# Attention pooling over user clicks on Trainium2: the PE sums of two 32-user blocks issued in two groups of 25 matmuls, one pair apart

## The chip, the cores and the metric

The kernel runs on the 8 cores of one Trainium2 chip. The batch of 4096 users is cut into 512 for each core; the cores do not talk to each other. The metric is device time in microseconds of the slowest core. Engines: PE is TensorE, DVE is VectorE, ACT is ScalarE, POOL is GpSimd, SP is SyncE (it only issues DMAs here).

## The reference

For each user there are 200 click vectors of 64 numbers and one news vector. A small network gives each click a weight, the weighted clicks are summed, and a second network makes a score of the sum and the news:

```python
emb = concatenate([user_click, news - user_click, news], axis=-1)
h = relu(bn(emb) @ att_W1 + att_b1)        # 192 -> 128
h = relu(h @ att_W2 + att_b2)              # 128 -> 64
ai = sigmoid(h @ att_W3 + att_b3)          # 64 -> 1
user = sum(ai * user_click, axis=1)        # over the 200 clicks
x = concatenate([user, news], axis=-1)     # then 128 -> 200 -> 80 -> 1, sigmoid
```

All is float32. The change concerns only the line `user = sum(...)`, and of that only two of the seven blocks of users.

## The kernel before

**Tiling.** Four users make a quad, two quads a pair. The 512 users of a core are 64 pairs (NP), cut into seven blocks: three of 128 users (numbers 0 to 2) and four of 32 users (3 to 6, eight quads or four pairs each). A core holds the attention weights of a block in `att`; in a 32-user block the 200 clicks of a user are spread over four groups of partitions, 50 in each.

**The loop.** PE, ACT and DVE each run the same loop over steps m = 0 to 66 and meet through semaphores. PE's step m (L520 to L537) is: `second` of pair m - 2 (layer 2, L463) in two halves, between and behind them `first` of the quads 2m and 2m + 1 (layer 1, L443), and in some steps `third` (layer 3, L492). ACT and DVE share the ReLUs: DVE takes the odd layer-2 outputs (L659) and half of the layer-1 outputs (L648), ACT the others (L350, L362). `second` at L459 waits for DVE's previous L659, as the odd layer-2 output has one bank. The layer-3 matmuls are held back and come four pairs at a time: those of block 3 in step 54, of block 4 in step 58, of block 5 in step 62. The step after them, ACT makes the weights of the block with a sigmoid (L371).

**The sums.** For the blocks of 128 users DVE does the weighted sums itself (`weigh`, L636), four or five of them at the end of each step. For the blocks of 32 users PE does it. POOL first makes a mask times weights (`picked`, L322) in two picks (PICKS = 2), each for 25 of the 50 click positions (TOK_MM = 25), into a ring of four. Then `sum_up(s)` on PE (L506 to L518) issues 50 matmuls of 64 columns (L516; two records each in the profile): pick 0 has the first 25, pick 1 the last 25. They accumulate in a stretch of bank ps_z that nothing else uses (block 5: in ps_x). ACT copies the result out (`users_out`, L342), one step after the sum.

**What sets the order.** All engines run their instructions in program order. `sum_up_at` (L110) places a block's sum three steps after its thirds: block 3 in step 57, block 4 in step 61, block 5 in step 65. Block 6 is summed in the tail, after the first part of the second network (L571). Two waits stand at the head of `sum_up` (clicks loaded, the bank stretch copied out by ACT), one ahead of each pick's matmuls (`pick_done`), and the last matmul raises `user_mm`, which lets ACT copy and POOL reuse the ring.

In the rows below a step on PE is seen as L463 x8, L443 x8, L463 x8, L443 x16 records, then L492 or L516 where the step has them; weight loads are PEld. Step 56 begins at 206.04 us on core 3.

Of the kernel before, what the change touches and what calls it, by code (L numbers as in the profile page):

```python
# [62 lines left out]
def attention_head(nc, clicks_T, clicks_d, clicks_t, news_q, news_n, att_params, din_params, out, dims):  # L63
# [24 lines left out]
    BY_PE = [s for s in range(NB) if BLOCK_USERS[s] <= USERS_MM]  # L88
# [7 lines left out]
    PICKS = TP[BY_PE[0]] // TOK_MM  # L96
# [6 lines left out]
    for j in range(NP):  # L103
        if j < NP - THIRD_EVERY:
            m = (j // THIRD_EVERY + 1) * THIRD_EVERY + L2_LAG
        else:
            m = j + L2_LAG + 1
        thirds_at[m].append(j)
    third_ends = [max(m for m in range(STEPS_M) if any(block_of[2 * j] == s for j in thirds_at[m])) for s in range(NB)]
    sum_up_at = {s: min(third_ends[s] + 3, STEPS_M - 1) for s in BY_PE}  # L110
# [4 lines left out]
    m = 0  # L115
    for s in BY_DVE:
        m = max(m, third_ends[s] + 1)
# [27 lines left out]
    with ExitStack() as ctx:  # L145
# [6 lines left out]
        def sem(name):  # L152
            return ctx.enter_context(nc.semaphore(name))
# [57 lines left out]
        pe_loaded = [sem(f"pe_loaded{i}") for i in range(len(BY_PE))]  # L211
# [18 lines left out]
        user_mm, user_out = sem("user_mm"), sem("user_out")  # L230
# [6 lines left out]
        def wait(eng, sem_, n):  # L237

            if n > 0:
                eng.wait_ge(sem_, n)  # L240
# [13 lines left out]
        def sums_by_pe(s):  # L254

            return (ps_x[:, 3, 0:D] if s == BY_PE[-2] else ps_z[:, SUM_AT:SUM_AT + D])
# [9 lines left out]
        def pick_number(s, i):  # L266

            return BY_PE.index(s) * PICKS + i
# [141 lines left out]
        def _(pe):  # L410
# [6 lines left out]
            for j, w in enumerate((w1a, w1b, w1c)):  # L417
                mm = pe.matmul(ps_z[:, 0:1], w[D:P, :], bn_b[D:P, j:j + 1], start=(j == 0), stop=(j == 2))
# [6 lines left out]
            def first(n, users):  # L425

                if n == 0 and users[0] == 0:
                    pe.wait_ge(wu_ready, 1)
                u = n // UNIT
                if users[0] == 0:  # L430
                    if u == 0:
                        pe.wait_ge(x_first[n], 16)
                    elif n % UNIT == 0:
                        pe.wait_ge(x_loaded[u % X_RING], 16 * (u // X_RING + (u % X_RING > 0)))

                    wait(pe, h1_dve_done, n - 1)
                    wait(pe, h1_act_done, n - 1)
                cols = slice(users[0] * T, (users[-1] + 1) * T)
                at = (n % UNIT) * TOK
                for h in range(2):  # L440
                    lanes = slice(h * D, (h + 1) * D)
                    for f in (slice(0, F2), slice(F2, F1)):
                        mm = pe.matmul(x_bank(n, h)[f, cols], wu[lanes, f],  # L443
                                       xT[lanes, u % X_RING, at + cols.start:at + cols.stop], start=True, stop=True)
                if users[-1] == 1:
                    mm.then_inc(l1_done, 1)

            def second(j, step):

                if step == 0:  # L450
                    pe.wait_ge(h1_dve_done, 2 * j + 2)
                    pe.wait_ge(h1_act_done, 2 * j + 2)
                    wait(pe, h2_act_done, j - 1)
                else:

                    pe.wait_ge(l2_half, j + 1)
                for i in (0, 1) if step == 0 else (1, 0):
                    if step == 0 and i == 1:
                        wait(pe, h2_dve_done, j)  # L459
                    f = i if step == 0 else 1 - i  # L460
                    rows = slice(f * F2, (f + 1) * F2)
                    for h in range(2):
                        mm = pe.matmul(ps_y[h * F2:(h + 1) * F2, y_bank(j, i), 0:TOK], w2[rows, :],  # L463
                                       h1[rows, (2 * j + i) % H1_RING, h * TOK:(h + 1) * TOK],
                                       start=(step == 0), stop=(step == 1))
                    if step == 1:
                        mm.then_inc(l2_odd if i else l2_even, 1)
                if step == 0:
                    mm.then_inc(l2_half, 1)

            def third(j):

                n = 2 * j
                pe.wait_ge(h2_act_done, j + 1)
                pe.wait_ge(h2_dve_done, j + 1)
                s = block_of[n]
                if n == FIRST[s]:

                    wait(pe, att_done, s)
                    if s - 1 in BY_PE[:-2]:  # L480
                        pe.wait_ge(user_out, BY_PE.index(s - 1) + 1)

                    if s == 0:
                        pe.wait_ge(din_ready, 2)
                        pe.wait_ge(bias3_done, 1)
                users, parts, tp = BLOCK_USERS[s], PARTS[s], TP[s]
                for i in range(2):
                    for e in range(2):
                        for part in range(parts):
                            lane = lane_of(users, n + i - FIRST[s], 0, e) + part * users  # L490
                            q, at = lane // 32, lane % 32
                            mm = pe.matmul(ps_z[32 * q:32 * q + 32, 0:tp], w3_slide[:, 30 - at:62 - at],  # L492
                                           h2[:, (n + i) % H2_RING, e * T + part * tp:e * T + (part + 1) * tp],
                                           start=(at == 0), stop=(at == 30))
                mm.then_inc(l3_done, 1)
# [6 lines left out]
            for h in range(2):  # L502
                mm = pe.matmul(ps_y[h * F2:(h + 1) * F2, 1, 0:B // 2], w2, by_half[:, h], start=True, stop=True)  # L503
            mm.then_inc(g_mm, 1)

            def sum_up(s):  # L506

                i = BY_PE.index(s)
                pe.wait_ge(pe_loaded[i], 16)
                wait(pe, user_out, i - 1)  # L510
                for j in range(PICKS):
                    k = pick_number(s, j)
                    pe.wait_ge(pick_done, k + 1)
                    for t in range(j * TOK_MM, (j + 1) * TOK_MM):
                        q, at = t % 4, (t % TOK_MM) * USERS_MM
                        mm = pe.matmul(sums_by_pe(s)[32 * q:32 * q + 32, :], picked[:, k % PICK_RING, at:at + USERS_MM],  # L516
                                       x_pe[:, i, t * D:(t + 1) * D], start=(t < 4), stop=(t >= TP[s] - 4))
                mm.then_inc(user_mm, 1)  # L518

            for m in range(STEPS_M):  # L520
                j = m - L2_LAG
                if j == 0:

                    pe.wait_ge(c_done, 1)
                    pe.wait_ge(g_done, 1)
                if 0 <= j < NP:
                    second(j, 0)
                if 0 < m < NP:
                    first(2 * m, (0,))
                if 0 <= j < NP:  # L530
                    second(j, 1)
                if 0 < m < NP:
                    first(2 * m, (1,))
                if m < NP:
                    first(2 * m + 1, (0, 1))
                for j in thirds_at[m]:
                    third(j)  # L537
                for s in BY_PE[:-1]:
                    if m == sum_up_at[s]:
                        sum_up(s)  # L540
                if m == HEAD_READY:

                    pe.wait_ge(din_params_loaded, 16)
                    for h in range(2):
                        mm = pe.matmul(ps_z[0:NH, h:h + 1], wd1[:, h * NH:(h + 1) * NH], bn_b[:, 3:4], start=True, stop=True)
                    mm.then_inc(bias_mm, 1)
                    pe.wait_ge(g_lanes_done, 3)
                    for s in range(NB):
                        mm = pe.matmul(ps_z[:, 2 + s:3 + s], g_lanes[:, s, :], w3, start=True, stop=True)  # L549
                    mm.then_inc(z0_mm, 1)  # L550
# [10 lines left out]
            def layer_1(part):  # L561
                pe.wait_ge(userT_out, part + 1)
                for h in range(2):
                    pe.matmul(d1_bank(part, h), wd1s[:, h * NH:(h + 1) * NH], catT[:, HEAD_USERS[part]], start=True, stop=True  # L564
                              ).then_inc(d1_mm, 1)
# [2 lines left out]
            pe.wait_ge(news_n_loaded, 16)  # L568
            pe.wait_ge(din_ready, 2)
            layer_1(0)  # L570
            sum_up(BY_PE[-1])  # L571
            user_columns(1)
            layer_1(1)
            for part, at in enumerate(HEAD_USERS):
                for h in range(2):
                    pe.wait_ge(d1_act, 2 * part + h + 1)
                    mm = pe.matmul(ps_x[0:ND2, 2 + part, at], wd2[:, h, :], d1v[:, h, at], start=(h == 0), stop=(h == 1))  # L577
# [206 lines left out]
```

## Time and profile before

| | us |
|---|---|
| median of 3 runs | 262.24 (261.31 to 276.23) |
| the profiled execution | 264.66 |
| its span, slowest core (core 3) | 263.1 |
| spans of all cores | 257.9 to 263.1 |
| PE busy | 243.6 (93%) |
| DVE busy | 168.3 (64%) |
| ACT busy | 143.4 (55%) |
| PE, L516 (the sums), 400 records | 6.5 |
| POOL, L322 (the picks), 8 | 12.5 |

The span goes from the first to the last instruction of a core. "Busy" is time in which an engine has at least one instruction in it; matmuls are pipelined, and their ends are modelled, so durations of PE are best read from one start to the next. An idle time "<-issue" is one in which the engine waited for nothing that the profile shows.

### The profile page before, as it was taken

To read this page: it belongs to the slowest core of one execution; us is meant where nothing else is said; L and a number is where in the kernel's file an instruction comes from. 1 tells how busy PE (TensorE), PEld (TensorE's weight loads), DVE (VectorE), ACT (ScalarE), POOL (GpSimd) and SP (SyncE) were. 2 spreads that over 40 slices of the span, in tenths; PEclk is the share of its full clock that TensorE was granted. 3 is DMA by queue.
4 is the path that set the end of the run, shared out by engine and by line. 5 is a ranking of instruction groups with operands and counts; after the bars stand their busy time and mean duration, and the time that the engine had idled before them with its cause. 6 is when DMAs were issued, how large, how long until landed. Compare 5 with 4: busy or idle time off the path is not lost.

```text
span 263.1 us, 10855 instructions; the slowest of 8 cores (257.9 to 263.1 us)
## 1 busy us (share of the span) xinstructions
PE 243.6 (93%) x3918; PEld 141.9 (54%) x3918; DVE 168.3 (64%) x621; ACT 143.4 (55%) x409; POOL 12.7 (5%) x12
## 2 busy tenths in 40 slices
PE   7798999989999979999989799999999996998974
PEld 2246556555556535565545465656555665765641
DVE  2465446444448849697959488889789772876121
ACT  2254457556677636566647366666666651654332
POOL 0000000000000000000000000000000403104040
PEclk9799799999999979999999999999999998999999
DMA  6999169999997837676767848688994451000000
GB/s 132 297 336 315 61 181 328 309 339 339 320 320 240 280 110 256 244 257 244 257 247 194 310 143 270 229 261 253 277 308 149 143 196 47 2 2 4 5 2 0
DMA packets 9636, 54.02 MB, mean 205 GB/s; under 512 B 1073, under 2 KB 1713, under 8 KB 9074
## 3 DMA queue, kind: packets, MB, share of 16 engines
q1 hardware_dynamic: 9586, 53.34, 62.1%
q8 instruction: 33, 0.54, 0.8%
q14 instruction: 17, 0.14, 0.2%
HBM read 53.33 MB, written 0.00 MB: 203 GB/s over the span
## 4 chain that ended last, share of the span: by engine, by line
PE 88%; issue 5%; DVE 3%; ACT 1%; DMA 1%; DVEq 0%; ACTq 0%
PE ps_y L463 37%; PE ps_x L443 34%; PE ps_z L492 10%; PE ps_z L516 2%; DMA pa<-att_params 1%; PE ps_y L564 1%; PE ps_x L577 1%; PE ps_x L516 1%; PE ps_z L549 1%; PE ps_x L558 1%; PE ps_y L423 0%; ACT L332 0%; PE ps_y L503 0%; PE ps_y L581 0%; DVE h L648 0%
## 5 line engine op out<-in xcount | busy, mean ns | idle before, releaser
L350 ACT ACTIVATE h<-ps_x,c 128x200 f32<-128x200 f32 x256 | 91.4, 424 | 92.2 <-PE ps_x L443 91.7
L463 PE MATMUL ps_y<-h,pa 64*64 64x400 f32 x1024 | 124.9, 521 | 3.2 <-issue 1.7
L443 PE MATMUL ps_x<-xT,wu 64*64 64x200 f32 (+1 forms) x1528 | 123.7, 398 | 4.5 <-issue 4.1
L443 PEld LDWEIGHTS ps_x<-xT,wu 64*64 64x64 f32 x1528 | 69.0, 135 | 50.6 <-issue 48.3
L648 DVE TENSOR_TENSOR h<-ps_x,neg_c 128x400 f32<-128x400 f32 x128 | 71.6, 570 | 13.4 <-PE ps_x L443 12.5
L659 DVE TENSOR_TENSOR h<-ps_y,neg_g 128x400 f32<-128x400 f32 x64 | 36.8, 575 | 57.9 <-PE ps_y L463 57.9
L463 PEld LDWEIGHTS ps_y<-h,pa 64*64 64x64 f32 x1024 | 41.1, 134 | 33.8 <-issue 21.7
L636 DVE SCALAR_TENSOR_TENSOR weighted<-chunk,att 128x200 f32<-128x200 f32 x192 | 58.6, 362 | 0.1
L362 ACT ACTIVATE h<-ps_y,g 128x200 f32<-128x200 f32 x128 | 47.8, 433 | 3.2 <-PE ps_y L463 3.2
L492 PE MATMUL ps_z<-h,w_slide 128*32 128x50 f32 (+1 forms) x896 | 27.6, 264 | 2.6 <-issue 2.6
L492 PEld LDWEIGHTS ps_z<-h,w_slide 128*32 128x32 f32 x896 | 18.2, 109 | 17.7 <-issue 14.7
L322 POOL TENSOR_TENSOR picked<-pd,att 128x800 f32<-128x800 f32 x8 | 12.5, 1558 | 240.1 <-ACT att L371 239.4
L636 DVE DVE_READ_ACCUMULATOR weighted<-chunk,att 128x1 f32 x192 | 16.0, 83 | 0.0
L711 DVE SCALAR_TENSOR_TENSOR h<-h 100x480 f32<-100x480 f32 (+1 forms) x4 | 1.7, 426 | 8.0 <-ACT h L395 7.8
L414 PE MATMUL ps_x<-h 128*128 128x512 f32 x6 | 5.0, 1001 | 1.9 <-DVE wn L594 1.9
L516 PEld LDWEIGHTS ps_z<-x_pe,picked 128*32 128x32 f32 x300 | 4.5, 110 | 2.0 <-issue 2.0
L516 PE MATMUL ps_z<-x_pe,picked 128*32 128x64 f32 x300 | 4.9, 220 | 0.0
L371 ACT ACTIVATE att<-ps_z,bias 128x50 f32<-128x50 f32 (+1 forms) x7 | 2.5, 357 | 4.5 <-PE ps_z L492 4.2
L414 PEld LDWEIGHTS ps_x<-h 128*128 128x128 f32 x6 | 1.9, 330 | 3.9 <-issue 3.9
L332 ACT ACT_TABLE_LOAD x1 | 1.3, 1283 | 4.4 <-DVE bn_v L598 4.4
L564 PE MATMUL ps_y<-catT,wd1s 128*100 128x480 f32 (+1 forms) x6 | 2.2, 468 | 1.2 <-ACT catT L389 1.2
L336 ACT ACTIVATE c<-ps_y,c 128x512 f32<-128x512 f32 x1 | 0.7, 687 | 4.4 <-PE ps_y L423 4.4
(64 smaller groups left out, 36.7 us busy)
## 6 DMA issues: line engine op xcount, KB each, us to landing
xT<-clicks_T SPq DMA_DIRECT2D x31, 800.0 KB, 7.3
chunk<-clicks_d SPq DMA_DIRECT2D x24, 800.0 KB, 8.4
x_pe<-clicks_t SPq DMA_DIRECT2D x4, 1600.0 KB, 13.6
xT<-clicks_T SPq DMA_DIRECT2D x4, 200.0 KB, 6.2
pd<-din_params SPq DMA_DIRECT2D x1, 262.5 KB, 8.9
newsT<-news_q SPq DMA_DIRECT2D x1, 256.0 KB, 5.7
pa<-att_params SPq DMA_DIRECT2D x1, 234.0 KB, 3.0
catT<-news_n SPq DMA_DIRECT2D x1, 128.0 KB, 9.2
```

What stands on the lines that cost most here:

```text
L322: nc.gpsimd.tensor_tensor(picked[:, k % PICK_RING, :].rearrange("p (t u) -> p t u", u=USERS_MM), sel[USERS_MM].unsqueeze(1).to_broadcast([ ...
L350: ins = act.activation(h1[:, n % H1_RING, at:at + T], x_bank(n, 1)[:, e * T:(e + 1) * T], ACT.Relu, bias=c[:, QUAD * n + 2 + e:QUAD * n + ...
L362: ins = act.activation(h2[:, k % H2_RING, e * T:(e + 1) * T], ps_y[:, y_bank(j, 0), e * T:(e + 1) * T], ACT.Relu, bias=g[:, 2 * k + e:2 * ...
L414: pe.matmul(ps_x[:, 3, :], warm[:, 0:P], warm, start=True, stop=True)
L443: mm = pe.matmul(x_bank(n, h)[f, cols], wu[lanes, f], xT[lanes, u % X_RING, at + cols.start:at + cols.stop], start=True, stop=True)
L463: mm = pe.matmul(ps_y[h * F2:(h + 1) * F2, y_bank(j, i), 0:TOK], w2[rows, :], h1[rows, (2 * j + i) % H1_RING, h * TOK:(h + 1) * TOK], star ...
L492: mm = pe.matmul(ps_z[32 * q:32 * q + 32, 0:tp], w3_slide[:, 30 - at:62 - at], h2[:, (n + i) % H2_RING, e * T + part * tp:e * T + (part + ...
L516: mm = pe.matmul(sums_by_pe(s)[32 * q:32 * q + 32, :], picked[:, k % PICK_RING, at:at + USERS_MM], x_pe[:, i, t * D:(t + 1) * D], start=(t ...
L564: pe.matmul(d1_bank(part, h), wd1s[:, h * NH:(h + 1) * NH], catT[:, HEAD_USERS[part]], start=True, stop=True).then_inc(d1_mm, 1)
L636: dve.scalar_tensor_tensor(weighted[:, d % 2, :], chunk[:, k % CHUNK_RING, at:at + T], 1.0, att_of(s), ALU.mult, ALU.mult, accum_out=user[ ...
L648: dve.tensor_tensor(h1[:, n % H1_RING, 0:TOK].rearrange("p (e t) -> p e t", e=2), x_bank(n, 0).rearrange("p (e t) -> p e t", e=2), neg_c[: ...
L659: dve.tensor_tensor(h2[:, k % H2_RING, :].rearrange("p (e t) -> p e t", e=2), ps_y[:, 1, 0:TOK].rearrange("p (e t) -> p e t", e=2), neg_g[ ...
```

## The change

`sum_up` takes a list of picks. The two waits at its head are made only with pick 0, the increment of `user_mm` only with the last. In the loop, the blocks 3 and 4 (those under `BY_PE[-2]`, which is 5) have pick 0 summed in the step before `sum_up_at` and pick 1 in that step: steps 56 and 57, and steps 60 and 61. Block 5 has both in step 65 and block 6 both in the tail, as before. Nothing is changed on other engines.

```diff
-            def sum_up(s):
+            def sum_up(s, picks):
 
                 i = BY_PE.index(s)
-                pe.wait_ge(pe_loaded[i], 16)
-                wait(pe, user_out, i - 1)
-                for j in range(PICKS):
+                if picks[0] == 0:
+                    pe.wait_ge(pe_loaded[i], 16)
+                    wait(pe, user_out, i - 1)
+                for j in picks:
                     k = pick_number(s, j)
                     pe.wait_ge(pick_done, k + 1)
                     for t in range(j * TOK_MM, (j + 1) * TOK_MM):
                         q, at = t % 4, (t % TOK_MM) * USERS_MM
                         mm = pe.matmul(sums_by_pe(s)[32 * q:32 * q + 32, :], picked[:, k % PICK_RING, at:at + USERS_MM],
                                        x_pe[:, i, t * D:(t + 1) * D], start=(t < 4), stop=(t >= TP[s] - 4))
-                mm.then_inc(user_mm, 1)
+                if j == PICKS - 1:
+                    mm.then_inc(user_mm, 1)
...
                 for s in BY_PE[:-1]:
-                    if m == sum_up_at[s]:
-                        sum_up(s)
+                    for j in range(PICKS):
+                        if m == sum_up_at[s] - (PICKS - 1 - j if s < BY_PE[-2] else 0):
+                            sum_up(s, (j,))
...
-            sum_up(BY_PE[-1])
+            sum_up(BY_PE[-1], range(PICKS))
```

## Rows read from the trace of the kernel before

**Rows 1.** The cores: span and mean granted TensorE clock.

```profile
core 0: 257.9 us, clock 0.991
...
core 3: 263.1 us, clock 0.972
```

**Rows 2.** The page: busy time by engine, and the chain that ended last.

```profile
PE 243.6 (93%) x3918; PEld 141.9 (54%) x3918; DVE 168.3 (64%) x621; ACT 143.4 (55%) x409; POOL 12.7 (5%) x12
...
PE 88%; issue 5%; DVE 3%; ACT 1%; DMA 1%; DVEq 0%; ACTq 0%
```

**Rows 3.** Timeline of PE, core 3: start us, us, instructions merged; steps held by nobody.

```profile
155.62 0.90 PE L463 MATMUL ps_y<-h,pa 64*64 64x400 f32 x8
...
158.37 0.90 PE L463 MATMUL ps_y<-h,pa 64*64 64x400 f32 x8
...
161.27 1.98 PE L492 MATMUL ps_z<-h,w_slide 128*32 128x200 f32 x32
```

**Rows 4.** Timeline of PE, core 3: steps 57 and 58 around block 3's sum.

```profile
208.83 1.11 PE L463 MATMUL ps_y<-h,pa 64*64 64x400 f32 x8
...
211.93 1.65 PE L516 MATMUL ps_z<-x_pe,picked 128*32 128x64 f32 x100
213.50 1.03 PE L463 MATMUL ps_y<-h,pa 64*64 64x400 f32 x8
...
214.68 0.90 PE L463 MATMUL ps_y<-h,pa 64*64 64x400 f32 x8
...
216.52 1.55 PE L492 MATMUL ps_z<-h,w_slide 128*32 128x50 f32 x110
220.19 0.45 PE L492 MATMUL ps_z<-h,w_slide 128*32 128x50 f32 x18 [2.12 <-issue]
```

**Rows 5.** Timeline of DVE, core 3: its L659 of steps 56, 57 and 58.

```profile
208.33 0.57 DVE L659 TENSOR_TENSOR h<-ps_y,neg_g 128x400 f32<-128x400 f32 x1
...
211.21 0.57 DVE L659 TENSOR_TENSOR h<-ps_y,neg_g 128x400 f32<-128x400 f32 x1
...
215.68 0.57 DVE L659 TENSOR_TENSOR h<-ps_y,neg_g 128x400 f32<-128x400 f32 x1 [1.49 <-PE ps_y L463]
```

**Rows 6.** Timeline of PE, core 3: steps 61 and 62 around block 4's sum.

```profile
227.83 1.11 PE L463 MATMUL ps_y<-h,pa 64*64 64x400 f32 x8
...
230.94 1.65 PE L516 MATMUL ps_z<-x_pe,picked 128*32 128x64 f32 x100
232.51 1.22 PE L463 MATMUL ps_y<-h,pa 64*64 64x400 f32 x7
...
233.91 0.90 PE L463 MATMUL ps_y<-h,pa 64*64 64x400 f32 x8
```

**Rows 7.** Timeline of PE, core 0: the same steps as in the group before.

```profile
221.66 1.20 PE L463 MATMUL ps_y<-h,pa 64*64 64x400 f32 x8
...
225.00 1.65 PE L516 MATMUL ps_z<-x_pe,picked 128*32 128x64 f32 x100
226.58 0.55 PE L463 MATMUL ps_y<-h,pa 64*64 64x400 f32 x1
...
228.69 0.90 PE L463 MATMUL ps_y<-h,pa 64*64 64x400 f32 x8
```

**Rows 8.** The page's DMA queues: packets, MB, share of 16 engines.

```profile
q8 instruction: 33, 0.54, 0.8%
```

**Rows 9.** DMA queues, core 3, packets that begin from 217.75 to 217.85 us.

```profile
q8 instruction: 1, 0.02, 56.6%
```

**Rows 10.** Timeline of POOL, core 3: both picks of block 3.

```profile
203.53 3.26 POOL L322 TENSOR_TENSOR picked<-pd,att 128x800 f32<-128x800 f32 x2 [202.84 <-ACT att L371]
```

**Rows 11.** DMA queues, core 3, packets that begin from 206.85 to 206.95 us.

```profile
q8 instruction: 1, 0.02, 81.7%
```

**Rows 12.** Busy time by stretch, core 3: each engine, then granted clock, DMA.

```profile
220.17:229.15 8.98, 8.96 (x118) 6.73 (x119) 4.88 (x19) 4.09 (x13) 3.11 (x2) 0.81 0.01 2
```

## The prediction

> **What bounds the kernel now.** The view of the cores comes first: all eight do the same work, and their spans lie between 257.9 and 263.1 us [rows 1]. The reader is to see how wide that band is, 5 us, beside anything that a move of 100 matmuls can do. The time of this execution is 264.66 us, 1.6 us more than the span of its slowest core, core 3. The median of the runs shown is 262.24 us; I sum against the profiled execution and carry the difference over to the median.
>
> The page then says which engine counts: PE is busy 93% of the span, and the chain that ended last is 88% PE and 5% "issue" [rows 2]. So a change pays only if it takes time out of PE's own stream: fewer or cheaper matmuls, a shorter wait at PE, or less issue time. I therefore read PE's order of time around the two sums that move, and ask of each step how long it would last if nobody held it up.
>
> A free step (40 matmul instructions on PE: 16 of L463, 24 of L443; 80 with their weight loads) lasts 158.37 - 155.62 = 2.75 us where another step follows, and 161.27 - 158.37 = 2.90 us where matmuls of the 128*32 shape follow [rows 3]. Changing shape thus costs 0.15 us on the way in.
>
> **What the change removes: nothing.** Per block, the same 50 matmuls (100 records) are issued with the same two waits on the picks, one wait on the load and one increment. The 100 records last 213.50 - 211.93 = 1.57 us [rows 4]; each half will last 0.79 us. The last half stays where the whole was, the first goes one step earlier. So all terms are side effects.
>
> **Term 1, DVE's lag.** In the view of DVE, L659 of step 56 ends at 208.33 + 0.57 = 208.90, while PE's L463 of step 57 began at 208.83 and lasts 1.11 us instead of 0.90: its odd half may write its bank only when that L659 is done (L459). DVE is then full: its next L659 begins at 211.21, 2.88 us later, against PE's 2.75; only after the sum has it an idle 1.49 us before 215.68 [rows 5]. Hence step 57 lasts 211.93 - 208.83 = 3.10 us, 0.20 over the free 2.90 [rows 3, 4]. With half a sum ahead of it, step 57 begins 0.79 us later than DVE needs, and the 0.20 goes: -0.20 us. Block 4 has the same in step 61: 230.94 - 227.83 = 3.11 us on core 3, -0.21 us [rows 6]; on core 0 it is 225.00 - 221.66 = 3.34 us, -0.44 us [rows 7]. Not gained, if DVE's backlog is longer than 0.79 us: no, as 1.49 us of idle follow.
>
> **Term 2, one more change of shape per block.** The way in costs 0.15 us. The way out: step 58, right after the sum, lasts 216.52 - 213.50 = 3.02 us, and DVE was idle by then, so 0.12 us over 2.90 [rows 4]. The trace shows no split sum, so this is bounded: at least 0.15 (way in alone), at most 0.27 per block. I take 0.27, since step 57 will stand right behind half a sum just as step 58 does behind a whole one: +0.54 us for two blocks.
>
> **Term 3, the instruction stream.** PE's instructions are read in packets: 33 on q8, 0.54 MB, 16 KB each [rows 8]. PE stops for "issue" at fixed places of its stream, after 110 of the 128 matmuls of block 4's thirds (2.12 us, [rows 4]) and again right after block 4's sum. Between the two lie 36 + 3 x 80 + 200 = 476 matmuls and weight loads, two packets' worth at some 240 each (waits fill the rest). A packet begins at 217.8 us [rows 9] and PE goes on at 220.19 [rows 4]: 2.4 us from its start to use. Where the tail of a packet is dense (1.57 us for 200 instructions, against 2.75 us for 80), PE outruns it. The stop behind block 4's sum: from L463's start to the next L463's, step 62 takes 233.91 - 232.51 = 1.40 us on core 3, against 214.68 - 213.50 = 1.18 in step 58 [rows 4, 6], so 0.22 us; on core 0, 228.69 - 226.58 = 2.11, so 0.93 us [rows 7]. That packet boundary does not move, since the instructions before it keep their number. But of the 240 before it, today 38 belong to step 61 (38/80 of 3.11 = 1.5 us) and 200 to the sum (1.57): 3.1 us. After the change 58 are the end of the first half, 80 a step, 100 the second half: 0.46 + 2.90 + 0.12 + 0.79 = 4.3 us. The 1.2 us more cover the 0.22 and the 0.93: -0.22 us on core 3. If the request lies behind the moved half, nothing is won: 0 to -0.22. I take the whole. The stop of 2.12 us stays: the 240 instructions ahead of it are the end of step 58 and thirds, as before.
> By the Trainium skill (Runtime: NRT & Kernel Launch, "Instruction fetch mechanics") blocks of 16 KiB are fetched ahead and the cost of crossing is mostly hidden; the size agrees with the trace, the 2.12 us stop does not. By that rule term 3 would be nil.
>
> **Waits that move.** The first half now stands before step 57, some 2.9 us earlier, at 208.98 (208.83 and the way in). It needs the load, long landed by the fact that nothing waits for it, and the first pick: POOL does both between 203.53 and 206.79 [rows 10]. 2.2 us to spare even for both; block 4's pair has the same distance of three steps and a set of thirds. Without that cover the first half would hold step 57, its L443 and thereby ACT and DVE, by up to a pick's 1.6 us. The last half ends as before, so user_mm, ACT's copy and the next block's thirds are not later. No DMA is moved.
>
> **Sum, core 3:** -0.20 - 0.21 + 0.54 - 0.22 = -0.09 us. On core 0: -0.20 - 0.44 + 0.54 - 0.93 = -1.03 us, but core 0 is 5 us early and sets nothing. So 264.66 becomes 264.6, and the median 262.24 becomes **262.1 us**.
>
> **Rivals.**
> (a) Forecast: the terms cancel, 262.1 us (0 to -0.4 with the bounds of terms 2 and 3). 0.58.
> (b) The change pays: on the core that ends last, the lags are those of core 0 and term 2 is at its lower bound: -0.20 - 0.44 + 0.30 - 0.93 = -1.3, so 261.0 us. For it: cores without a slow stretch show these lags. Against: such cores are the early ones. 0.22.
> (c) Slower: a new stop in block 3. Counting 480 instructions back from the 2.12 us stop (220 of thirds, 80 of step 58, the rest) puts a packet boundary today after 20 of the sum's 200 instructions; afterwards it falls (220 + 80 + 100 + 80) right behind the moved half. Its packet begins at 206.9 [rows 11], is usable at 209.3, and is needed today at 211.93 + 20/200 x 1.57 = 212.1, then at 208.98 + 0.79 = 209.8. From 0.5 us of delay on it is a stop. Price: from there up to 2.12 us, the longest stop seen here, and after that one PE's granted clock was 0.81 over 8.98 us, some of it at 1.2 instead of 2.4 GHz: (1 - 0.81) x 8.98 = 1.7 us [rows 12]. So +0.1 to +3.8; at its middle, 1.9, 264.0 us. Against: core 3 has the 0.5 us. 0.15.
> For the clock the Trainium skill (TensorE: Matmul & The Clock Gate, Part 1) says that activity releases a throttle which idleness brings back; the trace agrees, and by that rule (c) would cost its upper end.
> (d) Nothing is moved that counts: the last core is bound by slow stretches elsewhere, and is so by other ones in each execution: 262.2 us. 0.05.
>
> **Numbers.** (a) to (d) lie between 261.0 and 264.0. The three runs shown scatter by 0.9 us among the two close ones, which I add below and part of it above: 260.2 to 264.2 us; outside are the upper half of (c)'s price and a rarer gain, under 2 in 10. Two per cent, about what a measurement of this kernel can tell from no change, is 5.2 us. Faster by that: 0.01, as all terms of (b) together are 1.6. Slower by that: 0.02, (c) twice with its clock. Within: 0.97.
>
> **What would show it.** After: L516 in four runs of 50 records before the last two of 100; steps 57 and 61 at 2.9 to 3.0 us instead of 3.10 and 3.11 to 3.34; L463 behind the halves near 0.9 to 1.03; no issue stop behind block 4's sum, the one of 1.3 to 2.1 us in block 4's thirds still there. Wrong would be: a wait at the start of a moved half (picks late), steps 57 and 61 still over 3.1 (DVE not the cause), or an issue stop behind block 3's first half (c).

## The result, and the profile after

The changed kernel is slower: 265.62 us against 262.57 us, both medians of four executions on one chip; ratio 1.0128, 95% interval 1.0075 to 1.0181. A repetition with five rounds on another chip gave 1.011 (1.0039 to 1.018). The forecast was 262.1 us, in a range of 260.2 to 264.2. Medians count every execution; ratios and means over executions leave out those in which half of the chip ran at a visibly lower clock or the time was over 1.5% above the kernel's fastest.

Two words are used throughout. A "stop" is an idle time of PE marked "<-issue", in which it waits for nothing that the profile shows. Places in PE's stream are counted in records, two for each matmul: block 4's thirds have 128 records, each half of a sum 50.

First the page and the cores of the changed kernel.

```profile
span 263.7 us, 10855 instructions; the slowest of 8 cores (255.4 to 263.7 us)
...
PE 243.9 (92%) x3918; PEld 140.4 (53%) x3918; DVE 168.3 (64%) x621; ACT 143.2 (54%) x409; POOL 12.7 (5%) x12
...
q8 instruction: 33, 0.54, 0.8%
...
PE 88%; issue 5%; DVE 3%; ACT 1%; DMA 1%; DVEq 0%; ACTq 0%
```

```profile
core 0: 259.0 us, clock 0.979
...
core 3: 260.8 us, clock 0.999
core 4: 263.7 us, clock 0.971
...
core 6: 261.1 us, clock 0.987
```

Instructions, busy times and shares are close to those of [rows 1, 2, 8]; nothing on the page tells where 1.3% went, and the spans of these two single executions differ by only 0.6 us. So the answer has to come from PE's order of time. Core 4, which is the slowest now, around block 3 (timeline of PE: start us, us, instructions merged, idle before):

```profile
206.20 0.93 PE L463 MATMUL ps_y<-h,pa 64*64 64x400 f32 x8
...
209.12 1.27 PE L517 MATMUL ps_z<-x_pe,picked 128*32 128x64 f32 x50
210.49 1.01 PE L463 MATMUL ps_y<-h,pa 64*64 64x400 f32 x8
...
213.50 0.97 PE L517 MATMUL ps_z<-x_pe,picked 128*32 128x64 f32 x50
214.40 0.92 PE L463 MATMUL ps_y<-h,pa 64*64 64x400 f32 x8
...
217.32 1.55 PE L492 MATMUL ps_z<-h,w_slide 128*32 128x50 f32 x110
220.80 0.45 PE L492 MATMUL ps_z<-h,w_slide 128*32 128x50 f32 x18 [1.93 <-issue]
```

The halves are where the edit puts them. From the start of step 56 to that of step 58 it is 214.40 - 206.20 = 8.20 us. In the kernel before that stretch takes 7.46 us on each of the eight cores. The first half with its way out takes 210.49 - 209.12 = 1.37 us, the second 0.90; something holds PE up behind the first. Core 6 shows it openly:

```profile
203.07 0.93 PE L463 MATMUL ps_y<-h,pa 64*64 64x400 f32 x8
...
205.99 0.91 PE L517 MATMUL ps_z<-x_pe,picked 128*32 128x64 f32 x49
207.57 0.24 PE L517 MATMUL ps_z<-x_pe,picked 128*32 128x64 f32 x1 [0.66 <-issue]
207.91 1.01 PE L463 MATMUL ps_y<-h,pa 64*64 64x400 f32 x8
```

That is a stop after 49 of the 50 records of the moved half, the place that rival (c) named. The old stop, after 110 of the 128 records of block 4's thirds [rows 4], is still at its place. Behind it the clock fell on core 4 (busy time by stretch: each engine, then granted clock, DMA share, GB/s):

```profile
220.78:229.40 8.62, 8.60 (x150) 5.47 (x151) 4.53 (x17) 3.76 (x12) 3.12 (x2) 0.80 0.02 4
```

(1 - 0.80) x 8.62 = 1.7 us, the same loss as in [rows 12]. And block 4, steps 61 and 62, core 4:

```profile
228.48 0.97 PE L517 MATMUL ps_z<-x_pe,picked 128*32 128x64 f32 x50
229.38 0.92 PE L463 MATMUL ps_y<-h,pa 64*64 64x400 f32 x8
...
232.31 0.97 PE L517 MATMUL ps_z<-x_pe,picked 128*32 128x64 f32 x50
233.21 0.95 PE L463 MATMUL ps_y<-h,pa 64*64 64x400 f32 x8
...
234.31 0.90 PE L463 MATMUL ps_y<-h,pa 64*64 64x400 f32 x8
```

Step 61 takes 232.31 - 229.38 = 2.93 us; in step 62 it is 234.31 - 233.21 = 1.10 us from one start of L463 to the next. The lag and the stop of [rows 6, 7] (3.11 and 1.40 us on core 3, 3.34 and 2.11 us on core 0) are gone.

The cores of one execution differ by 8 us, so from here on I use means over the eight cores: stretches between starts of L463 in one profiled execution of each kernel, and the mean span over all executions that count. The columns: steps 56 and 57 with the sum or halves in them; block 4's thirds with the stop; step 59, in which a fall of the clock shows; steps 60 and 61; step 62 with block 5's thirds.

| kernel | 56-57 | thirds | 59 | 60-61 | 62 on | stop, mean | cores with a fall |
|---|---|---|---|---|---|---|---|
| before | 7.46 | 3.68 | 3.43 | 7.74 | 6.17 | 1.72 | 3 |
| before, again (null5) | 7.46 | 3.57 | 3.06 | 7.66 | 6.41 | 1.62 | 1 |
| after | 8.09 | 4.04 | 3.76 | 7.62 | 5.73 | 2.06 | 4 |
| after, again (again5) | 8.23 | 4.10 | 3.45 | 7.64 | 5.84 | 2.14 | 3 |
| only_block3 | 8.02 | 4.10 | 3.79 | 7.57 | 6.28 | 2.12 | 5 |
| only_block4 | 7.45 | 3.45 | 2.87 | 7.62 | 5.38 | 1.50 | 0 |
| before_pe28 | 8.68 | 2.91 | 2.87 | 7.50 | 4.72 | 0.92 | 0 |
| after_pe28 | 7.66 | 1.81 | 2.83 | 7.64 | 4.65 | none | 0 |

A "fall" is a stretch at the lower of the two clock levels (1.2 instead of 2.4 GHz) that begins in the stop or within 1.6 us behind it.

### The profile page after: what moved, and what is told of

It is laid out like the page before. It is cut to its first block, busy times and chain, and to the rows that moved or that the text cites. A ratio compares the mean times of both kernels' runs of the same rounds, so it can differ in the third digit from the quotient of the medians.

```text
span 263.7 us, 10855 instructions; the slowest of 8 cores (255.4 to 263.7 us)
## 1 busy us (share of the span) xinstructions
PE 243.9 (92%) x3918; PEld 140.4 (53%) x3918; DVE 168.3 (64%) x621; ACT 143.2 (54%) x409; POOL 12.7 (5%) x12
## 4 chain that ended last, share of the span: by engine, by line
PE 88%; issue 5%; DVE 3%; ACT 1%; DMA 1%; DVEq 0%; ACTq 0%
PE ps_y L463 37%; PE ps_x L443 34%; PE ps_z L492 10%; PE ps_z L517 2%; DMA pa<-att_params 1%; PE ps_y L567 1%; PE ps_x L580 1%; PE ps_x L517 1%; PE ps_z L552 1%; PE ps_x L561 1%; PE ps_y L423 1%; ACT L332 0%; PE ps_y L584 0%; DVE h L651 0%; PE ps_y L503 0%
## 5 line engine op out<-in xcount | busy, mean ns | idle before, releaser
L463 PE MATMUL ps_y<-h,pa 64*64 64x400 f32 x1024 | 123.1, 519 | 2.1 <-DVE h L662 1.0
L443 PEld LDWEIGHTS ps_x<-xT,wu 64*64 64x64 f32 x1528 | 68.1, 135 | 51.9 <-issue 50.1
L463 PEld LDWEIGHTS ps_y<-h,pa 64*64 64x64 f32 x1024 | 39.7, 133 | 31.7 <-issue 19.7
L492 PE MATMUL ps_z<-h,w_slide 128*32 128x50 f32 (+1 forms) x896 | 28.2, 268 | 3.1 <-issue 3.1
L517 PE MATMUL ps_z<-x_pe,picked 128*32 128x64 f32 x300 | 5.7, 221 | 0.1
```

Source lines behind the costliest of these rows:

```text
L443: mm = pe.matmul(x_bank(n, h)[f, cols], wu[lanes, f], xT[lanes, u % X_RING, at + cols.start:at + cols.stop], start=True, stop=True)
```

## The experiments

### Which block costs: null5, again5, only_block3, only_block4

The kernel before and the changed one, both unchanged, and the two halves of the edit alone:

```diff
-                        if m == sum_up_at[s] - (PICKS - 1 - j if s < BY_PE[-2] else 0):
+                        if m == sum_up_at[s] - (PICKS - 1 - j if s == BY_PE[0] else 0):
```

(`BY_PE[1]` in only_block4.)

> The kernel before, unchanged, timed against itself. Theory A (the 1.3% is chance: which core has a slow stretch in its granted clock, or a long issue stop, differs from run to run by more than the three runs of each kernel show): the ratio scatters too, half width of the interval about 0.4%, and single runs lie between 260 and 266 us. Theory B (the change costs 3.4 us): 1.000, with an interval narrower than 0.3% and no run over 263 us.

> The changed kernel, timed again with more rounds. Theory A: the ratio falls to 1.000 to 1.004, since the two traces differ by 0.4 us in block 3, -0.1 in block 4 and -0.3 behind its sum, and +0.3 us in the issue stop of block 4's thirds. Theory B: it stays at 1.010 or more.

> Only block 3's sum is split (steps 56 and 57), block 4's is whole in step 61. By the two traces: from step 56's start to step 58's start 7.9 us as in the changed kernel, against 7.46 before; block 4 as before, with its short issue stop behind the sum. Theory A: ratio within 0.3% of 1. Theory B: if the cost lies in block 3 (issue stop behind the first half), the ratio is that of the changed kernel, 1.010 or more.

> Only block 4's sum is split (steps 60 and 61). Block 3 as before, 7.46 us from step 56's start to step 58's. From step 60's start to step 62's start 7.6 us against 7.5 to 7.7 before, and no issue stop behind the sum. Theory A: ratio 0.998 to 1.001. Theory B: near 1.000 if the cost lies in block 3, 1.010 if it lies here.

| kernel | ratio | 95% | executions | mean span |
|---|---|---|---|---|
| before and null5 | 1.0019 | 0.9978 to 1.0059 | 24 | 259.4 |
| again5 | 1.011 | 1.0039 to 1.018 | 5 | 260.5 |
| only_block3 | 1.0113 | 1.0063 to 1.0163 | 5 | 261.2 |
| only_block4 | 0.9997 | 0.9957 to 1.0036 | 8 | 258.1 |

The loss is not chance: again5's interval lies above 1, null5's holds it. Block 3's half costs it all. Its 1.8 us of mean span can be found in the stretches (against null5): 0.56 in steps 56 and 57, 0.53 in the thirds, 0.73 in step 59, less 0.3 in the rest, 1.5 in all. Block 4's half takes 1.3 us off the mean span, 1.03 of it from step 62 on, where the stop behind its sum was. Its ratio is 1 all the same; why the last core does not gain is not shown, as in null5 the last core (core 0, 262.9 us) is one that has this stop. The waits of PE between 206 and 224 us, core 0, first null5, then again5 (line waited for: us in total, times, longest us):

```profile
PE ps_z L492 <- issue: 1.3, 1, 1.3
```

```profile
PE ps_z L492 <- issue: 2.2, 1, 2.2
PE ps_z L517 <- issue: 0.4, 1, 0.4
```

The stop in the thirds is longer, and a second one has come behind the moved half. In only_block4 the stop in the thirds is the old one (timelines of PE, cores 3 and 4):

```profile
218.64 0.45 PE L492 MATMUL ps_z<-h,w_slide 128*32 128x50 f32 x18 [1.44 <-issue]
...
216.94 0.45 PE L492 MATMUL ps_z<-h,w_slide 128*32 128x50 f32 x18 [1.57 <-issue]
```

### Is it the packets of PE's instructions: before_pe28, after_pe28

28 one-column matmuls into a corner of ps_x that nobody reads, ahead of PE's first wait on dve_step, in either kernel. They fall into idle time at the start of the kernel and shift every later instruction of PE by 112, about half a packet.

```diff
+            for i in range(28):
+                pe.matmul(ps_x[0:1, 3, i:i + 1], warm[:, 0:1], warm[:, 0:1], start=True, stop=True)
```

> The kernel before, with 28 one-column matmuls (56 records and their 56 weight loads) added on PE behind its three warm matmuls, where it waits for DVE anyway. Nothing after them changes, but each packet of PE's instructions now ends 112 instructions earlier in the program. Theory S (the time is set by where the packets end in the dense stretches): the issue stop in block 4's thirds, 1.3 to 2.5 us so far, falls below 0.5 us, that behind block 4's sum goes, the one in block 5's thirds is at most 1 us; ratio 0.985 to 0.997 against the kernel before. Rival D (DVE and ACT set the pace, the stops only take up time that would be waited anyway): the ratio stays within 0.3% of 1 or is over it by the 0.5 to 1 us of the added matmuls.

> The changed kernel with the same 28 one-column matmuls added. Theory S: the split's cost, 1.1% so far, is mostly the longer issue stop in block 4's thirds and the slow clock that follows it; with the packets ending elsewhere the stop is below 0.5 us and what is left of the split is 0.4 us in block 3, so the ratio against the kernel with the pads alone is within 0.3% of 1. Rival (the split costs its 3 us by itself, by shape changes and waits at its head): the changed kernel stays 1% over the padded kernel before.

Measured: 1.0012 (0.9969 to 1.0054) for the padded kernel before, and 0.9891 (0.985 to 0.9932) for the padded changed kernel, 261.28 us. Now the same split gains, 1.2% against the kernel with the pads alone. Theory S missed two of its numbers: for the padded kernel before it expected 0.985 to 0.997 and a stop under 0.5 us in block 4's thirds (it is 0.92), and for the pair a ratio within 0.3% of 1. It had not foreseen that the shifted packets put a new stop, 0.7 to 1.5 us, into the whole sum of block 3. The 1.0012 is also a balance and not the price of the pads: in the profiled executions, on the mean of the cores, steps 2 to 10 take 2.3 us longer than without pads and steps 21 to 40 are 4.5 us shorter. The timeline of PE in before_pe28, core 3:

```profile
205.87 1.31 PE L518 MATMUL ps_z<-x_pe,picked 128*32 128x64 f32 x76
208.15 0.54 PE L518 MATMUL ps_z<-x_pe,picked 128*32 128x64 f32 x24 [0.97 <-issue]
...
211.58 0.82 PE L494 MATMUL ps_z<-h,w_slide 128*32 128x50 f32 x56
213.33 1.16 PE L494 MATMUL ps_z<-h,w_slide 128*32 128x50 f32 x72 [0.92 <-issue]
```

Both stops are 24 + 40 + 56 = 120 matmul records apart, 240 instructions with weight loads, one packet. The old stop has moved 54 records towards the start, about the 56 records of the pads. And after_pe28, core 3:

```profile
206.00 0.90 PE L465 MATMUL ps_y<-h,pa 64*64 64x400 f32 x8
...
208.89 0.97 PE L519 MATMUL ps_z<-x_pe,picked 128*32 128x64 f32 x50
209.79 0.97 PE L465 MATMUL ps_y<-h,pa 64*64 64x400 f32 x8
...
212.75 0.97 PE L519 MATMUL ps_z<-x_pe,picked 128*32 128x64 f32 x50
213.65 0.92 PE L465 MATMUL ps_y<-h,pa 64*64 64x400 f32 x8
...
216.58 1.86 PE L494 MATMUL ps_z<-h,w_slide 128*32 128x50 f32 x128
218.37 0.98 PE L465 MATMUL ps_y<-h,pa 64*64 64x400 f32 x8
```

There is no stop and no fall in blocks 3 and 4 on any of the eight cores. 8.68 + 2.91 us became 7.66 + 1.81, 2.1 us, of 2.7 in mean span (256.8 against 259.6). This trace also gives the price of a split without stops: 7.66 - 7.46 = 0.20 us in block 3, with term 1's gain already in it; in block 4, 7.64 against 7.66 to 7.74, nothing.

The Trainium skill (Runtime: NRT & Kernel Launch, "Instruction fetch mechanics") says that crossing from one block to the next is mostly hidden. That is so in blocks 3 and 4 of after_pe28, and not in the kernels above, with 0.9 to 2.1 us on the mean at one crossing.

### How far must they be shifted: after_pe64, before_pe64, after_pe20

The same with 64 pads, 256 instructions or a whole packet, and with 20.

> The changed kernel with 64 one-column matmuls added behind the warm matmuls: 256 more instructions on PE, one whole packet. Theory S (where the packets end decides): everything returns to what the changed kernel shows: about 8.4 us from step 56's start to step 58's, an issue stop of 1.9 us or more in block 4's thirds at the same matmul, and a ratio of 1.008 to 1.015, 2 us or more over the kernel with 28. Rival W (it is the added matmuls as such that help, by their activity at the start): the ratio stays at 0.99, and the stop is gone as with 28.

> The kernel before with the same 64 matmuls. Theory S: 7.7 us from step 56's start to step 58's and a stop of 1.3 to 2.1 us in block 4's thirds, as in the kernel before without pads. Rival W: no stop there.

> The changed kernel with 20 of the one-column matmuls: packets end 80 instructions earlier than in the changed kernel, 32 later than with 28. Theory S: the packet that now ends in the middle of block 3's second half (with 28) ends near the start of the second half; no stop in either half; the next ends after about 70 of block 4's 128 thirds, with a page of step 58 and 140 thirds' instructions behind a half sum, a stop of 0 to 0.5 us; ratio 0.985 to 0.995. Rival W: 0.99 as with 28.

after_pe64: 1.0167 (1.0077 to 1.0258). The stops are back where they were, after 110 of 128 records on all eight cores, mean 2.19 us, four of them with a fall; steps 56 and 57 take 7.93 us; before_pe64 has 1.72 us and two falls. Core 3 of before_pe64 for the place:

```profile
223.84 1.55 PE L494 MATMUL ps_z<-h,w_slide 128*32 128x50 f32 x110
226.68 0.45 PE L494 MATMUL ps_z<-h,w_slide 128*32 128x50 f32 x18 [1.29 <-issue]
```

The whole time of these two says nothing on the split: the single execution of before_pe64 took 273.23 us, after_pe64's median is 271.45. 64 pads no longer fit into the idle time at the start: on the mean of the cores, step 2 begins 3.1 and 3.4 us later than without them. after_pe20: 1.0034 (0.9985 to 1.0083), where 0.985 to 0.995 was expected. There is no stop and no fall in blocks 3 and 4 (7.62 and 1.76 us), but the gain is lost in other stretches, with mean span 261.0: in the profiled executions steps 21 to 50 take 4.0 us more than in after_pe28 and the end behind step 65's start 1.2 us more. So the place of the packets counts over the whole kernel, and 28 is a good one, not a rule.

### Is it DVE's packet: after_dve32, before_dve32

DVE reads instructions too, and one of its packets lay near PE's. 32 one-element memsets ahead of DVE's wait on the parameters move it away.

```diff
+        pad = sb("pad", [P, 64])
...
+            for i in range(32):
+                dve.memset(pad[0:1, i:i + 1], 0.0)
```

> The changed kernel with 32 one-element memsets added on DVE, early, where it waits for its first load. So DVE's own instruction packets (q14) end 32 instructions earlier, about one step. In all cores seen so far a packet of q14 begins within 0.4 us of PE's packet for the end of block 4's thirds. Theory F (PE's packet is served together with or behind DVE's, and the split moves DVE against PE, which makes it later): with the two apart, the stop falls from 1.9 to 3.0 us to 1.3 to 1.6 or less. Rival P (PE's packet depends on PE alone): the stop stays 1.85 to 3.0 us on the eight cores.

> The kernel before with the same 32 memsets on DVE. Theory F: the stop in block 4's thirds, 1.29 to 2.54 us, becomes shorter too, or its spread over the cores does. Rival P: 1.3 to 2.5 us, as before.

Stops of 1.98 us (split) and 1.60 us (not), as without the memsets; steps 56 and 57 8.03 and 7.45 us. One execution each, 269.84 and 266.29 us, which decides nothing on the time; the stops decide: it is not DVE's packet, which in before_dve32 begins 3.2 to 4.5 us ahead of PE's instead of within 0.8 us of it (seven of eight cores of the kernel before).

### Is it being early, or being split: whole_early

Both sums whole, a step earlier.

```diff
-                        if m == sum_up_at[s] - (PICKS - 1 - j if s < BY_PE[-2] else 0):
+                        if m == sum_up_at[s] - (1 if s < BY_PE[-2] else 0):
```

> Neither block is split, but both sums are issued whole one step earlier, in steps 56 and 60. What follows step 57 is as in the changed kernel but for the second half's 25 matmuls. If the longer stop in block 4's thirds comes from the sum standing right ahead of step 58 being shorter or absent, it is 1.9 us or more here too. If it comes from the split as such, it is 1.3 to 1.6 us as before. By the packets' places a stop may also come inside the sum of step 56, some 100 instructions in.

265.41 us in the profiled execution, mean span 262.0. Steps 56 and 57 take 7.52 us, with a second stop on one core only (0.66 us on core 6, inside the moved sum); but the one in the thirds is 3.05 us (2.66 to 3.75), with a fall on six cores. Core 0:

```profile
212.62 1.59 PE L492 MATMUL ps_z<-h,w_slide 128*32 128x50 f32 x110
217.31 0.61 PE L492 MATMUL ps_z<-h,w_slide 128*32 128x50 f32 x18 [3.09 <-issue]
```

With nothing moved the stop is 1.7 us, with half of the sum 2.1, with the whole 3.05: the less of the dense sum stands right before step 58, the longer the stop two stretches later.

The same traces show what else shifts by this. SP loads chunks of clicks (800 KB) for DVE's own sums into a ring, and each load waits at L287 until DVE has freed a place. One of them is issued near the start of step 58. Core 0 of before, after and whole_early, where step 58 begins at 209.51, 209.28 and 209.73 us (timelines of SP):

```profile
209.39 0.33 SPq L288 DMA_DIRECT2D chunk<-clicks_d  x1
...
209.79 0.33 SPq L288 DMA_DIRECT2D chunk<-clicks_d  x1
...
211.28 0.33 SPq L288 DMA_DIRECT2D chunk<-clicks_d  x1
```

That is 0.12 us before step 58 begins, then 0.51 and 1.55 us after it, the same to 0.01 us on all eight cores of each kernel: DVE does not move with PE's sum, so PE's steps slide against DVE's loads. The stretches in which the load's 0.82 MB move, on the same three cores (columns as above, the last one GB/s):

```profile
210.34:213.15 2.81, 2.81 (x92) 1.73 (x88) 1.47 (x3) 1.11 (x4) 0.00 (x0) 1.00 0.92 298
...
210.75:213.76 3.01, 3.01 (x134) 2.10 (x126) 2.40 (x10) 2.04 (x6) 0.00 (x0) 1.00 0.81 281
...
212.25:215.00 2.75, 1.97 (x118) 1.41 (x110) 2.75 (x12) 1.95 (x6) 0.00 (x0) 1.00 0.89 307
```

PE's packet begins at 213.06, 213.76 and 214.99 us, just as the load ends, and the stops are 1.57, 2.13 and 3.09 us. Packets that begin in 213.05 to 213.15, 213.7 to 213.8 and 214.95 to 215.05 us:

```profile
q8 instruction: 1, 0.02, 71.0%
...
q8 instruction: 1, 0.02, 60.0%
...
q8 instruction: 1, 0.02, 60.1%
```

In the 13 traces that have this stop after record 110 and DVE's usual pace, the packet begins between 0.7 us before and 0.5 us after the end of the load on 100 of 104 cores. No run moves the load by itself; the next two come nearest.

### Does DVE's lag matter: before_dve4, after_dve4

`STEPS_A_PAIR = (4, 4, 4)` instead of `(4, 4, 5)`: DVE has less to do in these steps.

> The kernel before, with DVE doing four instead of five weighted sums per step in the third block (they end three steps later). DVE then needs about 2.6 us for a step instead of 2.9 and no longer lags behind PE. Theory L (DVE's lag is the 0.20 us of step 57): step 57 lasts 2.9 us instead of 3.10, so from step 56's start to step 58's 7.5 us instead of 7.72. The stop in block 4's thirds: 1.3 to 1.6 us by either theory.

> The changed kernel with the same lighter DVE. Theory L' (the longer stop in block 4's thirds comes from DVE, which lags when the whole sum does not stand ahead of step 58): with no lag the stop is 1.3 to 1.6 us. Rival N (it comes from what PE itself runs ahead of step 58): it stays at 1.9 us or more. Block 3 from step 56's start to step 58's: 8.2 to 8.5 us, since nothing is left to be gained by the split; 0.7 us or more over the lighter kernel before.

One execution each (268.76 and 270.04 us, against 264.49 for the kernel before), which says nothing on the time. Unsplit, steps 56 and 57 take 7.25 instead of 7.46 us on every core: -0.21, the lag of term 1. Split, the stop in the thirds falls to 1.26 us (0.76 to 1.72), with no fall on any core. Unsplit it stays at 1.64. Core 0 of after_dve4:

```profile
218.20 1.55 PE L492 MATMUL ps_z<-h,w_slide 128*32 128x50 f32 x110
220.50 0.45 PE L492 MATMUL ps_z<-h,w_slide 128*32 128x50 f32 x18 [0.76 <-issue]
```

The second stop behind the first half shows openly on two cores (0.66 and 0.94 us); steps 56 and 57 take 8.10 us, 0.85 more than unsplit, as term 1 has nothing left to gain. The lighter DVE also issues its load earlier, 2.3 us before step 58 begins in before_dve4 and 2.7 to 4.1 in after_dve4, and the load is over 0.7 to 3.9 us before PE's packet begins. With the load out of the way the split no longer lengthens the stop (1.26 against 1.64 us). That agrees with the load as what made it longer; the 1.64 us that stay in before_dve4 have another reason.

### The half further off, and the best version: two_apart, two_apart_timed, two_apart_pe28, after_pe28_again

```diff
-                        if m == sum_up_at[s] - (PICKS - 1 - j if s < BY_PE[-2] else 0):
+                        if m == sum_up_at[s] - (2 * (PICKS - 1 - j) if s < BY_PE[-2] else 0):
```

> The halves are two steps apart: the first in steps 55 and 59, the second in 57 and 61 as in the changed kernel. Everything from the start of step 57 on is the changed kernel's. Theory N (what stands ahead of step 58 decides): the stop in block 4's thirds is again 1.9 to 2.2 us. Rival (it is the packet before that counts, where the first half lies): it changes by 0.3 us or more.

> Halves two steps apart, no added matmuls, timed. Against the changed kernel it lacks the stop behind the first half (block 3 in 7.54 us instead of 8.4), but it keeps the stop of about 2.0 us in block 4's thirds and so the slow clock behind it. Theory S: ratio 0.998 to 1.006, under the changed kernel's 1.011. If the stop in block 4's thirds alone makes the cost: 1.008 or more.

> Halves in steps 55 and 57 (59 and 61), with the 28 added matmuls. The first half then relieves DVE one step earlier. Theory S: the packets end outside block 3's dense stretches as with the 28 and one step apart, so block 3's two steps and two halves take 7.5 us, as without pads, against 7.9; ratio 0.985 to 0.991.

> The changed kernel with 28 added one-column matmuls, timed once more. Theory S (the places where packets end decide): 0.989 as before, at most 0.995. If the first result was luck of its chip: 1.000 to 1.011.

| kernel | ratio | 95% | mean span | stop in the thirds | falls |
|---|---|---|---|---|---|
| two_apart, two_apart_timed | 1.0003 | 0.9925 to 1.0082 | 261.1 | 2.04, 2.09 | 0, 5 |
| two_apart_pe28 | 0.9885 | 0.9801 to 0.9968 | 258.2 | none | 0 |
| after_pe28_again | 0.9826 | 0.9727 to 0.9924 | 257.8 | none | 0 |

(The kernel before on that chip: mean span 261.2.) Two steps apart, there is no stop behind the first half (both halves and steps 56 and 57 take 7.54 us, the same 360 instructions 7.46 before and 8.09 after), and the stop in the thirds is as long as one step apart: the second stop depends on where the first half lies, the longer old one only on what stands from step 57 on. Whether the longer stop alone costs time is not shown: 1.0003 has an interval up to 1.0082, too wide to say how much of the 1.1% each stop has. The version that beats both kernels is after_pe28: 1.1% and 1.7% faster on two chips.

## Why the prediction was wrong

**The step that failed** is in term 3: "The stop of 2.12 us stays: the 240 instructions ahead of it are the end of step 58 and thirds, as before." Place and instructions are as before, the length is not. Over eight cores it is 1.50 to 1.72 us in five kernels with block 3 whole (before, null5, before_dve32, before_pe64, only_block4) and 1.98 to 2.19 in the five with it split one step apart (after, again5, only_block3, after_dve32, after_pe64): 2.10 against 1.63 on the mean, +0.5 us, for which the sum had 0. The same groups show a fall of the clock on 7 of 40 and on 19 of 40 cores; a fall costs 1.7 us, so 12/40 x 1.7 = 0.5 us more on the average core. A stop of 2 us does not always bring one: two_apart has eight of 1.7 to 2.8 us and no fall. The mean clock over all executions (0.985 before, 0.983 null5, 0.986 only_block4; 0.982 again5, 0.981 only_block3) points the same way, but weakly, as before_pe28 has 0.982 without a fall here. Behind the step stands a wrong idea: that a stop's length follows from how dense the packet ahead of it is. The split leaves the packet ahead unchanged and makes the one before that sparser, and the stop grows. "No DMA is moved" failed with it: in DVE's time the load does not move, but against step 58 its issue goes from -0.12 to +0.51 us on all cores of these kernels (+0.14 in before_dve32), and PE's packet begins as the load ends.

**Rival (c)**, with 0.15, is what happened at its place: the stop behind block 3's first half, counted out from the packets, is there, at records 49 to 50. Its price was 0.4 to 0.6 us on the mean (8.09 to 8.23 less 7.66), up to 1.1 us on core 6 (8.74), the lower part of the 0.1 to 3.8 given. "Core 3 has the 0.5 us" was no margin: its first half takes 1.10 us in the changed kernel instead of 0.90, and in again5 core 3 has an open stop of 0.39 us. Its 264.0 us was 1.6 us short of the 265.62; it did not have the longer old stop.

**Term 1** held: steps 57 and 61 take 2.9 to 3.0 us instead of 3.10 to 3.34, and before_dve4, where DVE has less to do, shows the same -0.21 without the split.

**Term 2** was mis-sized. With term 1, the forecast for block 3 was -0.20 + 0.27 = +0.07 us; after_pe28 has +0.20. The steps came out near the forecast: step 56 takes 0.12 us more (forecast 0.15, the way in), step 57 0.14 less (forecast 0.08, from 0.20 less and 0.12 more). What the sum left out is in the halves: from their start to the next L463 they take 0.90 us each, not 0.79, 1.80 for the 1.57 of the whole sum, +0.23. In block 4 it is 0 or a little less (7.62 against 7.66 and 7.74), forecast +0.06.

**Term 3's other part** held: the stop behind block 4's sum is gone in all kernels that split it. From one start of L463 to the next, step 62 takes 1.66 us on the mean of the cores before (1.68 in null5) and 1.10 after, -0.6 us, between the 0.22 and 0.93 read on two cores.

**The waits on load and picks** held: no half waits for either. The range "0 to -0.4" of rival (a) is a little off by its own bounds: with term 2 at 0.54 and term 3 at nil the sum is +0.13.

**The sum again**, per average core, again5 against null5: +0.77 in steps 56 and 57, +0.53 in the thirds, +0.39 in step 59, -0.02, -0.57 from step 62 on, -0.1 in step 58: +1.0 us. Mean spans say 260.5 - 259.4 = +1.1. The time of the slowest core grew by more (1.1% of 264 is 2.9 us, 1.0 to 4.8 by the interval); a cause that strikes some cores and not others weighs more on the last of eight, but how much more is argued here and not shown.

**Open:** in full, why the packet behind the old stop begins when it does. The end of DVE's load is the nearest thing that the traces show, and no run has moved it alone. In the changed kernel on core 4 it begins in the window 218.4 to 218.6 us, at 218.48, and PE goes on at 220.80:

```profile
q8 instruction: 1, 0.02, 30.1%
```

That is 2.3 us, as the 2.4 us from 217.8 to 220.19 were [rows 4, 9]; the stop in block 4's thirds has 2.2 to 2.9 in all traces. So what varies is mostly the start. The time that the packet ahead takes does not order the stops: it is 212.40 - 208.15 = 4.25 us in before_pe28, with a stop of 0.92 us, and as much in after_pe28 (24 records of the second half, step 58, 56 of the thirds: 0.43 + 2.93 + 0.82 = 4.2 us), with none; and neither DVE's packet nor the distance of the halves sets them. With the load away the split kernel's stop falls to 1.26 us and the unsplit one's stays at 1.64; what sets those, the runs do not tell. A run that issues the chunk load a few steps earlier or later, all else unchanged, would decide on the load.

## What to carry to other kernels

In a stream of small dense matmuls, instruction reading is a resource of its own: an edit that moves matmuls and changes no count of them still moves where packets end against the dense places, and can cost or gain 1% by that alone. Time an edit of order at two phases, with some half a packet of harmless instructions ahead, before judging it: here the same split was 1.1% slower at one and 1.2% faster at the other. Look also at what the other engines' loads do then: a load that is paced by another engine stands still while PE's stream is reordered, and can come to lie over an instruction packet. Where a stop for "issue" stands after the same matmul on every core, read it on all cores: its length differed by over 1 us between cores, and one core's margin is no margin.

## What was unexpected of the hardware

- A stop at an unchanged place grew with what stood over 3 us ahead of it: 1.6 to 1.7 us, 2.1 with half a sum moved away, 3.05 with all of it. PE's packet began between 0.7 us before and 0.5 us after the end of an 800 KB data load on 100 of 104 cores, whether that came early or late.
- 28 matmuls that do nothing turn the split from 1.011 to 0.989, while the unsplit kernel with them stays at 1.0012.
- All falls of the clock in steps 58 and 59 begin in such a stop or within 1.6 us behind it: there are none in the 32 cores of the four kernels without one (one core of after_pe28_again has 0.2 us), nor in before_pe28, whose stops were at most 1.5 us. The Trainium skill (TensorE: Matmul & The Clock Gate, Part 1) has it that idleness brings the throttle back; these traces agree, at 1.7 us a time.
- A group of 50 records after a wait costs 0.90 us, where 100 cost 1.57.
